# A woven feed forward, paired projections in two attentions, and stages written out without loops

### What is the reference?

```python
def _L1_attn_ref(x, Wq, bq, Wk, bk, Wv, bv, Wu, bu):      # 8 heads of 64
    q = (x @ Wq + bq).reshape(b, t, h, e)                 # k, v alike
    scores = jnp.einsum('bihe,bjhe->bhij', q, k) / jnp.sqrt(e)
    scores = jnp.where(j >= i, -jnp.inf, scores)
    ...
def _L1_ffn_ref(x, ...):                                  # after its own attention of expert heads: mixed
    hn = layernorm(mixed + resid, ln_g, ln_b)             # over 16 features of each of 4 heads
    fx = hn per token
    pm = fx == 0
    hx = relu(where(pm, 0, fx @ fc1_w.T + fc1_b))
    hx = where(pm, 0, hx @ fc2_w.T + fc2_b)
    fout = layernorm(hx + fx, fnorm_g, fnorm_b)
    fg = softmax(fout @ fgate_w.T)                        # one gate per head
    return fout * fg
def _L2_ffn_ref(x, ...):                                  # begins with an attention with rotary positions
    h = _rmsnorm(x, ln1_w)
    q, k = h @ wq.T, h @ wk.T                             # 4 heads, 2 key heads, of 16
    q = q * cos + _rotate_half(q) * sin                   # k alike
    ...
```

### What was edited?

It does three things. The feed forward of the expert heads goes from two streams in step to 16 chains woven together, each a set number of rounds behind the last, with four sets of buffers. In the second attention and the routed attention the projections multiply over 64 rows instead of 128 (of which 64 were zeros), in pairs, one of each pair on the lower and one on the upper half of TensorE's rows; the input is transposed twice over into both halves, and the job order is altered; in all `Flow` stages the mask products are issued after the jobs of a new slot, -1. And nearly all loops on the engines are written out (`turns`), with constants in the place of registers.

```diff
+def turns(body, first, last):
+    for k in range(first, last):
+        body(k, k % 2)
...
     def bodies(self, eng, body):
         body(0, 0)
-        with eng.Fori(0, (GROUPS - 2) // 2) as i0:
-            body(i0 * 2 + 1, 1)
-            body(i0 * 2 + 2, 0)
+        turns(body, 1, GROUPS - 1)
...
 def second_attention(K):
-    front = Front(K, "ln", (1e-5,))
+    front = Front(K, "ln", (1e-5,), dup=True)
...
         def qjob(u, c):
-            return ("vec", lambda pe, b, g: pe.matmul(b[:, :], K.W("a1_q")[:, c * P:(c + 1) * P], x, start=True, stop=True),
+            return ("vec", lambda pe, b, g: pe.matmul(b[:, :], K.W("a1_q")[half(c), c // 2 * P:(c // 2 + 1) * P], K.xU[half(c), :], start=True, stop=True),
...
-        place = {("val", 0): (0, 0), ("val", 1): (0, 1), ("val", 2): (0, 2), ("val", 3): (1, 0), ("front", 0): (-5, 2),
+        place = {("val", 0): (0, 0), ("val", 1): (0, 0), ("val", 2): (0, 2), ("val", 3): (0, 2), ("front", 0): (-5, 2),
...
 def head_feed_forward(K, sx, mixed):
-    H, D, FT, U = 4, 16, 8, 2
-    STEPS, N, R = TILES // (FT * U), FT * C, FT * 4
+    H, D, FT, U = 4, 16, 8, 4
+    CHAINS, N, R = TILES // FT, FT * C, FT * 4
+    LAG, ROUNDS = 11, 44
...
+        def weave(step):
+            for now in range((CHAINS - 1) * LAG + ROUNDS):
+                for c in range(CHAINS):
+                    if 0 <= now - c * LAG < ROUNDS:
+                        step(c, now - c * LAG)
...
                     v.tensor_scalar(var[u][:, :], var[u][:, :], 1.0 / D, None, ALU.mult).then_inc(st[u].sem, 1)
-                    yield
+                    yield from pause(3)
                     v.wait_ge(rs[u].sem, rs[u].after(i, k))
...
-            with v.Fori(0, STEPS) as i:
-                alive = [stream(i, u) for u in streams]
-                while alive:
-                    alive = [s for s in alive if next(s, "end") != "end"]
+            running = [chain(c) for c in range(CHAINS)]
+            weave(lambda c, r: next(running[c]))
...
         @block.gpsimd
-            with g.Fori(0, STEPS) as i:
-                for k in range(2):
-                    for u in streams:
...
+            def step(c, r):
+                i, u = c // U, c % U
+                if r in (7, 28):
```

More of the change, by code:

```diff
@@ L348, in _ @@
                 a.wait_ge(feat_r.sem, c + 1)
[L349 to L356, removed]
+                for i in range(c * per_chunk, (c + 1) * per_chunk):
+                    u = i % 2
+                    a.wait_ge(emb_ps.sem, i + 1)
+                    a.activation(fstage[:, u, :], feat[:, i * GT:(i + 1) * GT, :], ACT.Copy).then_inc(staged.sem, 1)
+                    a.wait_ge(ft_ps.sem, i + 1)
+                    a.activation(featT[:, u, :], K.bank[u][:, 0:P], ACT.Copy).then_inc(ft_sb.sem, 1)
         @block.tensor
@@ L361, in _ @@
             pe.sem_inc(emb_ps.sem, 1)
[L362 to L371, removed]
+            for i in range(GROUPS):
+                u = i % 2
+                pe.wait_ge(staged.sem, i + 1)
+                pe.transpose(K.bank[u][:, 0:P], fstage[:, u, :], K.W("ident")).then_inc(ft_ps.sem, 1)
+                pe.wait_ge(ft_sb.sem, i + 1)
+                pe.wait_ge(emb_r.sem, i - u + 1)
+                pe.matmul(K.bank[2 + u][:, 0:GT * C], featT[:, u, :], K.W("coef"), start=True, stop=True).then_inc(emb_ps.sem, 1)
         @block.vector
@@ L409, in _ @@
             v.sem_inc(emb_r.sem, 1)
[L410 to L415, removed]
+            for i in range(GROUPS):
+                v.wait_ge(emb_ps.sem, i + 2)
+                v.tensor_copy(K.hgroup(i), K.bank[2 + i % 2][:, 0:GT * C].rearrange("p (j c) -> p j c", j=GT)).then_inc(emb_r.sem, 1)
 def late_weights(K, image):
@@ L1320, in pe_scores, with pe_masks @@
                 ins = pe.matmul(b[:, c:c + w], lhsT, rhs, start=n == 0, stop=False, skip_group_check=True)
-        for b in banks:
+    def pe_masks(self, pe, u, t):
+        K, pair = self.K, self.pair(u, t)
+        for b in [K.bank[b] for b in SCORE_BANKS[t % 2]]:
             for c, w, m in pair.masks:
@@ L1508, in body @@
                     self.pe_scores(pe, g, u, s)
-                for slot in range(3):
+                for slot in range(-1, 3):
                     for job in self.at.get((s, slot), ()):
                         self.tensor_job(pe, job, g, u)
-                    if slot < 2:
+                    if slot == -1 and self.runs(g):
+                        self.pe_masks(pe, u, s)
+                    if 0 <= slot < 2:
                         gg, uu, t = self.back(g, u, s - self.lag)
@@ L1542, in body @@
                 normalise(g, s, -1)
+                for job in self.at.get((s, -1), ()):
+                    self.move_job(v, "vec", job, g, u)
                 if self.runs(g):
@@ L2119, in head_feed_forward @@
         half = ctx.enter_context(nc.sbuf_tensor("ff_minus_half", [P, R], F32))
[L2120 to L2127, removed]
+        names = ("ff_vec", "norm_stats", "norm_rstd", "normed", "turned_in_psum", "turned_ready", "hidden1_in_psum", "hidden1_moved",
+                 "hidden1_ready", "products_in_psum", "head_gate_shifted", "head_gate_exps")
+        counts = [[K.count(n + str(u)) for u in sets] for n in names]
+        vec, st, rs, nd, tp, tr, h1p, h1m, h1r, pp, gsh, gex = counts
+        hs, pl = K.count("halves_set"), K.count("norm_pool")
+        VEC = 26
+        for both, per in zip(counts, (VEC, 2, 2, 2, 2, 2, 2, 2, 1, 2, 1, 1)):
             for c in both:
@@ L2137, in _ @@
             v.wait_ge(hs.sem, hs.base + 1)
-            for u in streams:
+            for u in sets:
                 v.memset(fxT[u][C:P, :], 0.0)
@@ L2145, in _, with chain @@
             v.wait_ge(hs.sem, hs.base + 2)
-            def stream(i, u):
+            def chain(c):
+                i, u = c // U, c % U
                 done = [0]
@@ L2155, in lk, with pause @@
                     v.wait_ge(vec[u].sem, vec[u].after(i, done[0]))
+                def pause(n):
+                    for _ in range(n):
+                        yield
                 def norm(t, g, b, k):
@@ L2189, in stream @@
                 yield from norm(y[u], "f1_ng", "f1_nb", 2)
-                v.tensor_tensor(r3(y[u][:, :]), r3(y[u][:, :]), row16("f1_nb"), ALU.add).then_inc(fo[u].sem, 1)
-                yield
-                v.wait_ge(gp[u].sem, gp[u].after(i, 1))
-                logits = K.bank[4 * u + 1][:, 0:R].rearrange("p (a c) -> p a c", c=H)
+                v.tensor_tensor(r3(y[u][:, :]), r3(y[u][:, :]), row16("f1_nb"), ALU.add).then_inc(nd[u].sem, 1)
+                yield from pause(4)
+                v.wait_ge(pp[u].sem, pp[u].after(i, 2))
+                logits = K.bank[2 * u + 1][:, 0:R].rearrange("p (a c) -> p a c", c=H)
                 gate = fg[u][:, :].rearrange("p (a c) -> p a c", c=H)
@@ L2196, in stream @@
                 v.tensor_tensor(gate, logits, over(m[u][:, 0:FT], H), ALU.subtract).then_inc(gsh[u].sem, 1)
-                yield
+                yield from pause(2)
                 v.wait_ge(gex[u].sem, gex[u].after(i, 1))
@@ L2215, in _ @@
             g.memset(half[:, :], -0.5).then_inc(hs.sem, 1)
-            with g.Fori(0, STEPS) as i:
-                for k in range(2):
-                    for u in streams:
-                        g.wait_ge(st[u].sem, st[u].after(i, k + 1))
-                        K.settle(g)
-                        g.tensor_scalar(work[u][:, :], var[u][:, :], 1e-8, None, ALU.add).then_inc(pl[u].sem, 1)
-                        g.wait_ge(pl[u].sem, pl[u].after(i, k + 1))
-                        g.tensor_tensor(rstd[u][:, :], work[u][:, :], half[:, :], ALU.pow).then_inc(rs[u].sem, 1)
+            pooled = [0]
@@ new lines, in step @@
+            def step(c, r):
+                i, u = c // U, c % U
+                if r in (7, 28):
+                    k = (7, 28).index(r) + 1
+                    g.wait_ge(st[u].sem, st[u].after(i, k))
+                    K.settle(g)
+                    g.tensor_scalar(work[u][:, :], var[u][:, :], 1e-8, None, ALU.add).then_inc(pl.sem, 1)
+                    pooled[0] += 1
+                    g.wait_ge(pl.sem, pl.base + pooled[0])
+                    g.tensor_tensor(rstd[u][:, :], work[u][:, :], half[:, :], ALU.pow).then_inc(rs[u].sem, 1)
@@ L2225, in _ @@
+            weave(step)
         @block.tensor
         def _(pe):
-            with pe.Fori(0, STEPS) as i:
-                def turn(src, ready, out, bank):
-                    for u in streams:
-                        pe.wait_ge(ready[u].sem, ready[u].after(i, 1))
-                        K.settle(pe)
-                        for j in range(FT):
-                            ins = pe.transpose(K.bank[4 * u + bank + j // 4][0:C, (j % 4) * P:(j % 4 + 1) * P], src[u][:, j * C:(j + 1) * C],
-                                               K.W("ident"))
-                        ins.then_inc(out[u].sem, 1)
-                def products(src, ready, weight, width, out, bank):
-                    for u in streams:
```

(111 more changed lines are left out.)

148 lines of the change are left out of this document (68 added, 80 removed).

### What does the profiler show before the change?

How to read it: one execution, slowest core, us unless ns; L and a number is a source line. 1 busy time by engine, 2 the same in 40 slices (tenths; PEclk the granted TensorE clock), 3 DMA queues, 4 the chain that set the end, 5 groups by cost and what they waited for, 6 DMA issues and landing times. The chain is left out here.

```text
span 9334.3 us, 183555 instructions
## 1 busy us (share of the span) xinstructions
PE 7719.5 (83%) x55440; PEld 5388.7 (58%) x55632; DVE 5694.3 (61%) x15119; ACT 4269.9 (46%) x11851; POOL 2647.8 (28%) x3117
## 2 busy tenths in 40 slices
PE   1777999999998999999622999867778888778998
PEld 0455777666666666666422666644445555446776
DVE  1555777655555766776544666677767666454554
ACT  0222444465665766766411888733333333223443
POOL 5111455433332000000133454433332222002222
PEclk9766999999999999999765999988889999668999
DMA  1000000000000000000000000000000000000000
GB/s 29 0 0 0 0 0 0 0 0 0 0 0 13 2 2 2 2 2 3 1 0 0 1 0 0 0 0 0 0 0 0 0 0 0 0 0 0 0 0 18
DMA packets 22560, 18.23 MB, mean 2 GB/s; under 512 B 20784, under 2 KB 20912, under 8 KB 21680
## 3 DMA queue, kind: packets, MB, share of 16 engines
q1 hardware_dynamic: 18096, 13.49, 0.5%
q0 software_dynamic: 4096, 0.27, 0.1%
HBM read 9.55 MB, written 4.19 MB: 1 GB/s over the span
## 5 line engine op out<-in xcount | busy, mean ns | idle before, releaser
L1349 DVE TENSOR_REDUCE negmax<-bank 128x2 f32<-128x512 f32 (+4 forms) x2176 | 1149.8, 575 | 572.5 <-PE bank L1323 393.0
L1408 POOL TENSOR_TENSOR probs<-probs,rden 128x512 f32<-128x512 f32 (+2 forms) x1408 | 1053.1, 774 | 1440.3 <-DVE rden L1358 1161.8
L2509 PEld LDWEIGHTS bank<-weights,f_hidden 128*128 128x128 f32 x10240 | 1243.8, 193 | 297.5 <-DVE f_weighted L2730 147.1
L2509 PE MATMUL bank<-weights,f_hidden 128*128 128x64 f32 x10240 | 1315.7, 276 | 0.0
L1379 ACT ACTIVATE probs<-bank,negmax 128x128 f32<-128x128 f32 (+1 forms) x2560 | 1052.9, 438 | 113.5 <-DVE negmax L1349 111.9
L2485 PE MATMUL bank<-f_xT,weights 64*128 64x512 f32 x3624 | 1007.6, 649 | 109.4 <-DVE f_hidden L2739 59.1
L2567 ACT ACTIVATE f_hidden<-bank,weights 128x512 f32<-128x512 f32 x1032 | 653.4, 684 | 972.1 <-PE bank L2485 972.1
L1332 PEld LDWEIGHTS bank<-weights,probs 128*128 128x128 f32 x6912 | 818.5, 145 | 404.0 <-issue 344.9
L1332 PE MATMUL bank<-weights,probs 128*128 128x128 f32 x6912 | 1008.3, 278 | 29.0 <-POOL probs L1408 27.2
L1396 ACT ACTIVATE probsT<-bank 128x512 f32<-128x512 f32 (+2 forms) x960 | 540.9, 563 | 868.8 <-PE bank L1332 866.3
L221 POOL TENSOR_SCALAR rwork<-mv 128x4 f32<-128x4 f32 x364 | 82.9, 228 | 2876.0 <-DVE mv L197 2813.6
(11 more groups left out here) (335 smaller groups left out, 12961.1 us busy)
## 6 DMA issues: line engine op xcount, KB each, us to landing
out<-h SPq DMA_DIRECT2D x8, 512.0 KB, 6.7
turn_rows<-in_turns,ids POOLq DMA_INDIRECT x128, 2.3
weights<-in_image SPq DMA_DIRECT2D x1, 1296.0 KB, 8.0
weights<-in_image SPq DMA_DIRECT2D x1, 1284.5 KB, 15.0
weights<-in_image SPq DMA_DIRECT2D x1, 1240.0 KB, 8.9
weights<-in_image SPq DMA_DIRECT2D x1, 1189.0 KB, 11.4
masks_in<-in_masks SPq DMA_DIRECT2D x1, 960.0 KB, 4.9
weights<-in_image SPq DMA_DIRECT2D x1, 816.5 KB, 5.4
```

The costliest lines, as they stand in the source:

```text
L1349: ins = v.tensor_reduce(self.nm[:, t % 4, k, r:r + n], b[:, c:c + n * w].rearrange("p (a b) -> p a b", a=n), AX.X, ALU.max, negate=True)
L1408: ins = p.tensor_tensor(x, x, self.rd[:, s, k, r:r + n].rearrange("p (a b) -> p a b", b=1).to_broadcast([P, n, w]), ALU.mult)
L2509: ins = pe.matmul(bank[:, at:at + C], hT[:, c % R, j * P:(j + 1) * P], self.w2[:, w * C:(w + 1) * C], start=(opens and j == 0 and e == 0) ...
```

### How long did it take before?

| what | before |
|---|---|
| median of 3 runs | 9331.36 us (9319.24 to 9334.42) |
| profiled execution, its own time | 9336.54 us |
| span of the profile | 9334.3 us |
| instructions in the span | 183,555 |
| TensorE matmul busy | 7719.5 us (83%) |
| VectorE busy | 5694.3 us (61%) |
| ScalarE busy | 4269.9 us (46%) |
| GpSimd busy | 2647.8 us (28%) |
| instruction fetch, two queues | 2.92 MB and 1.56 MB |
| mean granted TensorE clock | 0.896 of full speed |

### What was predicted before the run?

Each stage was priced by its own limit: waiting in the feed forward, TensorE in the second attention. Gains of 169 + 165 + 40 + 47 + 30 = 451 us gave 8880 us, 8 times in 10 between 8730 and 9080 us.

### Did it help?

Change in run time: -4.9%.

The changed kernel takes 8867.9 us (median of 4 runs, 8865.85 to 8869.37), against 9330.5 us before: ratio 0.9506, 95% interval 0.9489 to 0.9522. The profiled execution has a span of 8867.5 us, 159,289 instructions (183,555 before), and a mean granted TensorE clock of 0.911 (0.896). The instruction queues moved 7.54 and 2.64 MB instead of 2.92 and 1.56 MB.

A forecast was written before the change was run, and what follows sets the result against it.

The forecast's parts named there:

- all five terms: Whole kernel: 169 feed forward, 165 second attention, 40 routed attention, 47 expert-head loops, 30 registers; sum 451 us saved.
- registers: Loops outside the expert heads' attention: fewer register instructions give perhaps 30 us.
- Feed forward: 169 counted: Expert heads' feed forward, bound by waiting: 252 + 96 + 30 = 378 us, 169 us less.
- the collision: Woven feed forward: a chain's second power comes one round ahead of the first power two chains later; together 11.7 us.
- Second attention: 165 counted: Second attention, TensorE-bound: projection records fall from 0.52 to 0.28 us; 184 us go, 165 counted for other waits.
- Routed attention: 40 counted: Routed attention, TensorE busy 595.84 of 845 us at clock 0.82: four paired projections give perhaps 40 us.
- Loops: 77 counted: Expert heads' attention: 15 jumps of 3.1 us removed, 47 us; fewer register instructions elsewhere, perhaps 30 us.
- The way to be slower: Straight code fetched throughout stops TensorE 3.1 us per group in nine stages: 893 us more, about 9770 us; slower 0.07.

### Why the prediction came out in the sum and missed in its terms

The prediction was 8880 us and the kernel takes 8867.9 us. The direction and the sum came out, but all five terms were off, by about a quarter (feed forward) to a factor of three (registers), and they cancelled: 451 us counted, 463 us measured. That the number is so near is luck.

**Main cause of the outcome.** The three parts of the change are worth, in the changed kernel: straight code 226 us (with all loops put back it took 9093.9 us), the paired projections 153 us (with them taken out 9020.9 us), and the woven feed forward the 128 us of its stage, which was not run alone. With the loops back 69 us came back in the expert heads, 69 in the routed attention, 50 in the last attention, 30 in the second mixture and 13 in the second attention. The three parts add up to more than 463 us, mainly because 51 us in the routed attention come only when pairs and straight code are both there. The new slot -1 plays no part: no stage places a job in it, so the mask products still follow their scores directly.

**Feed forward: 169 counted, 128 measured; the term's size.** I had added VectorE's work, 6 us of waiting for GpSimd's powers in each of 16 chains, and 30 us at the ends. The wait for the powers was well sized: 103 us in 16 chains, 6.4 us each. What I left out is VectorE's wait for the gate's products, 50 us. These products run behind TensorE's transposes and themselves take 3.4 us a chain, at a clock of 0.54; all else came to 16 us instead of 30. The kernel before had shown VectorE's wait for them, and the weave left it nearly as it was:
```profile
DVE ff_gate_work L2195 <- PE bank L2242: 54.4, 16, 5.2
```
With the chains 12 rounds apart instead of 11 the stage fell from 418 to 369 us. GpSimd, which at 11 takes the two powers without a pause, then stands idle 1.0 us between them, so the collision was there; but of VectorE's waits those for the powers fell by 33 us and the one for the gate's products by 38 us, so what the collision alone cost is not shown.

**Second attention: 165 counted, 74 measured; the term's size.** The reasoning was that TensorE is the limit and a projection record falls from 0.52 to 0.28 us. TensorE is still the limit (busy 97% of the stage), but both rates came from busy times, in which a record's modelled end overlaps the next one. From start to start, over 108 us of the timeline, a projection record takes 0.476 us before and 0.255 us after. Yet the transposes' records rose from 0.122 to 0.150 us (48 of them a group) and the 256-column scores' from 0.133 to 0.170 us (32 a group). A step before,
```profile
2318.34 1.02 PE L1689 MATMUL bank<-xT_upper,weights 128*128 128x512 f32 x2
2319.29 1.14 PE L1320 MATMUL bank<-a_kT,a_qT 64*128 64x256 f32 x8
2320.36 0.40 PE L1323 MATMUL bank<-masks 128*128 128x128 bf16 x4
```
and one after:
```profile
2316.38 1.36 PE L1705 MATMUL bank<-xT_upper,weights 64*128 64x512 f32 x4
2317.34 1.26 PE L1325 MATMUL bank<-a_kT,a_qT 64*128 64x256 f32 x8
2318.54 0.40 PE L1331 MATMUL bank<-masks 128*128 128x128 bf16 x4
```
Behind a pair of projections the next work starts 0.96 us after the pair's first record, which is what one projection took before (0.95 us), but the scores behind them then take 1.20 us instead of 1.07. Of 24 x 0.22 = 5.2 us that a group should save, 48 x 0.028 + 32 x 0.037 = 2.5 us come back this way; the stage gained 74/32 = 2.3 us, and the rest lies in smaller differences. What comes back is in part waiting: once a group the value products start 0.9 us behind the start of the last transpose ahead of them instead of 0.2 us, some 0.7 us of the transposes' 1.3. The waits are no slip of the order: moving two jobs turned a wait of 0.63 us into one of 1.19 us on a bank, and the stage stayed at 1060 us. How much is overlap behind a pair and how much waiting for the two job banks was not run apart.

**Routed attention: 40 counted, 100 measured; the term's size, and a cause that I had not named.** Pairs alone gave 31 us, close to my 40, and straight code alone 18. Together they gave 100. The difference is in how fast TensorE's products run: with loops, pairs took TensorE's busy time in the stage from 617 to 611 us only, as the granted clock over the middle of the stage fell from 0.82 to 0.78; with straight code they took it from 609 to 545 us, the clock at 0.85 without and with pairs. In one group with the loops back, the wait ahead of the projections is 2.15 instead of 1.92 us, and the same products behind it take 1.78 instead of 0.97 us and 1.80 instead of 1.00 us, nearly the ratio of the clock's two levels, 1.2 and 2.4 GHz. TensorE's idle time in the whole stage is the same within 3 us with and without the loops (243 and 240 us), so what in the loops tips the clock is not shown.

**Loops: 77 counted (47 for the jumps in the expert heads, 30 for registers everywhere), 165 measured in the stages that only straight code touched; the step that failed.** I held that a loop costs what it shows at its jump, and little elsewhere. The jump was there: the expert heads lost 67 us. But it is not TensorE's alone: with only TensorE's loops written out that stage gained 10 us, because VectorE still stood 2.8 us at its own loop's head. And in stages where no jump shows, straight code gave 52 us (last attention) and 35 us (second mixture). In the last attention a group fell by 1.6 us. ScalarE's table load at the head of each pass, 1.28 us, was the obvious reading and is wrong: without it the stage took 555.4 us, as before. About 1.0 us lies between the start of the first projection and the first masking (6.9 us before, 5.9 after), where the same matmuls run faster: the clock is granted at 0.72 instead of 0.60. Of the two levels that is the lower one for some four fifths of the stretch before, and for somewhat over half of it after. That the clock can be a cause and not only a symptom was shown by adding four useless products to TensorE's idle time in the kernel before, with all its loops: clock 0.85, stage 471 instead of 555 us, whole kernel 110 us faster in the median. The other 0.6 us a group are some 0.1 us each between VectorE's operations, which the trace shows but no run took away by itself. The second mixture's 35 us, with the clock up from 0.94 to 0.96 over the stage, were not run apart.

The Trainium skill's page "TensorE: Matmul & The Clock Gate", section "Loop structure matters more than you think", says that the loop nest decides whether matmuls keep the full clock: back to back they do, with a long wait ahead of each they do not. The last attention agrees: 0.60 with 3.45 us of waiting ahead of the value products, 0.85 with most of that time filled. The changed kernel's 0.72 stands beside a wait of 4.06 us at the same place, so the length of this one wait does not decide alone. The Trainium skill's page "ScalarE: Activation LUTs", section "What ACT_TABLE_LOAD costs", gives about 1283 ns for the load and about 1380 ns more for a drain; the trace agrees on the load, 1283 ns each, but shows no such drain behind it, as the exponential starts 0.01 us after the load's end.

**The way to be slower** was fetching straight code, priced at 893 us if each group stopped TensorE. The fetch rose from 4.48 to 10.18 MB, about 1 GB/s over the whole kernel, and no stage took longer than before.

### What carries over to other kernels?

Before counting a gain in a stage whose granted clock is below 1, ask whether the change moves TensorE across the clock's two levels. In the routed attention, pairs took work away while the loops stayed, the clock fell from 0.82 to 0.78 and they gave 31 us; on straight code the clock stayed at 0.85 and they gave 82. Price matmuls from start to start in the timeline and not by busy time over count, and charge what stands behind a pair with its tail. A stop seen at one engine's loop head gives little until every engine that stops at the same place is freed (10 us of 67 here).

### What did the runs show of the hardware that was not expected?

- Adding work made the kernel faster: four 128x512 products a group, which nothing reads, brought it from 9332.1 to 9222.5 us.
- A loop's head cost about 3 us on TensorE and on VectorE in the stage in which the kernel before fetched 3.55 of its 4.48 MB of instructions. Straight code fetched 2.33 MB there and showed no such stops; that the fetch is what makes the stop was not run apart.
- Two improvements that gave 18 and 31 us alone gave 100 us together: with loops the paired products lowered the granted clock (0.82 to 0.78), with straight code they did not (0.85).
- The same woven feed forward took 418, 408 and 412 us in three kernels that differ only in other stages, at granted clocks of 0.54, 0.60 and 0.58 (one profiled execution each).
